# Injection products of a selective scan: 64-row diagonal blocks on two banks for all three TensorE groups

### Which function is being tuned?

```python
dt = jax.nn.softplus(jnp.einsum('blr,er->ble', dt_in, dtw) + dtb)
A = -jnp.exp(A_log)
def step(h, inp):
    dt_t, B_t, C_t, u_t = inp
    dA = jnp.exp(dt_t[..., None] * A)                          # decay
    h = dA * h + (dt_t * u_t)[..., None] * B_t[:, None, :] # injection
    return (h, jnp.einsum('ben,bn->be', h, C_t))            # sum over n of h * C
```

### Which lines change?

Groups 1, 2 and 3 all get their injection from TensorE by diagonals; nothing is scaled by ScalarE, and in the `STATE_ONLY` stage VectorE no longer multiplies the injection of group 1 (`inject_spread` falls away). A diagonal has 64 rows: one product takes 64 tokens of the contraction and makes 64 tokens of two states (128 columns). The rows 0 to 63 write to one bank of a pair of banks, the rows 64 to 127 to the other, and the two states lie in turn, so that VectorE reads a state with a stride of two elements over both banks. An injection waits for two scans of the step before and not for one, and is told for two states at once. The diagonals take half the space (three tiles of 128x1024 in place of two of 128x2048), and `BUFFERS` is 6. The small stores that write B on the diagonals move 4 neighbouring elements where they moved single ones. At the start VectorE makes three sets of diagonals in place of two, the first of them before its first injection.

```diff
-POOL_GROUP, SCALED_GROUP, DIAG_GROUPS = 0, 1, (2, 3)
+POOL_GROUP, DIAG_GROUPS = 0, (1, 2, 3)
+TILES = 2
+ROW = P // TILES
+PAIR = 2
+DIAG = NT * GROUP * ROW
-BUFFERS = 5
+BUFFERS = 6
+        def injected_by_pe(k, n):
+            if k % NG in DIAG_GROUPS:
+                return pairs[n // PAIR][:, n % PAIR::PAIR]
+            return slot[n][:]
+        def await_slot(engine, u, k, n):
+            before = GROUP * (step(u, k) - 1)
+            if before >= 0:
+                engine.wait_ge(scan_done, before + n // PAIR * PAIR + PAIR)
             def inject(u, k, states):
...
-                for n in states:
-                    made = GROUP * step(u, k) + n
-                    if g == SCALED_GROUP:
-                        pe.wait_ge(scaled_made, GROUP * (EC * outputs(u) + c) + n + 1)
-                    pe.wait_ge(scan_done, made - GROUP + 1)
-                    for t in range(NT):
-                        to = slot[n][:, t * P:(t + 1) * P]
-                        if g == SCALED_GROUP:
-                            i = pe.transpose(to, scaled[:, n * NT + t, :], ident[:])
-                        else:
-                            i = pe.matmul(to, dtuT[:, t, c * P:(c + 1) * P], diag_b[DIAG_GROUPS.index(g)][:, n * NT + t, :],
-                                          start=True, stop=True)
-                    i.then_inc(pe_inject_made, 1)
+                    for q in sorted({n // PAIR for n in states}):
+                        await_slot(pe, u, k, q * PAIR)
+                        for t in range(NT):
+                            for h in range(TILES):
+                                rows = slice(h * ROW, (h + 1) * ROW)
+                                to = slot[q * PAIR + h][:].rearrange("p (r b n) -> p b r n", b=NT, n=PAIR)[:, t]
+                                i = pe.matmul(to, dtuT[rows, t, c * P:(c + 1) * P], diag_of[rows, q, t], start=True, stop=True)
+                        i.then_inc(pe_inject_made, PAIR)
...
-            def scale_by_b(v, c):
...
-                elif by_vector(u, k) and states[0] == 0:
-                    inject_spread(u, k)
```

More of the change, by code:

```diff
@@ L107 @@
              "exact": 15.25, "dtu2": 15.75, "dtu3": 15.75},
-    "first": {"diagonals0": 1, "diagonals1": 1.75, "rest1": 17.25, "sum1": 17.5, "dtu1": 17.5, "dtu2": 17.75,
+    "first": {"diagonals1": 0.5, "diagonals2": 1.75, "rest1": 17.25, "sum1": 17.5, "dtu1": 17.5, "dtu2": 17.75,
               "dtu3": 18.5},
@@ L183, in by_pool @@
     return k % NG == POOL_GROUP
[L186 to L193, removed]
 def injections(u, k):
-    def kind(w, i):
-        return by_pool(i), by_vector(w, i)
-    return sum(kind(w, i) == kind(u, k) for w in range(u + 1) for i in range(STEPS if w < u else k + 1))
+    return sum(by_pool(i) == by_pool(k) for w in range(u + 1) for i in range(STEPS if w < u else k + 1))
 def saved_alike(j, k):
@@ L249, in sem @@
             return ctx.enter_context(nc.semaphore(name))
-        bank = [ctx.enter_context(nc.psum_tensor(f"bank{i}", [P, TOK], F32)) for i in range(8)]
+        pairs = [ctx.enter_context(nc.psum_tensor(f"bank{2 * q}{2 * q + 1}", [P, PAIR * TOK], F32)) for q in range(GROUP // PAIR)]
+        bank = [pairs[i // PAIR][:, i % PAIR * TOK:(i % PAIR + 1) * TOK] for i in range(GROUP)]
+        bank += [ctx.enter_context(nc.psum_tensor(f"bank{i}", [P, TOK], F32)) for i in range(GROUP, 8)]
         slot, ysum, work = bank[0:4], bank[4:6], bank[6:8]
-        diag_rows = nc.dram_tensor("diag_rows", [P * (DIAGONALS * GROUP * TOK + 1)], F32).ap()
+        diag_rows = nc.dram_tensor("diag_rows", [P * DIAGONALS * DIAG + GROUP * NT * ROW], F32).ap()
         bc_rows = [nc.dram_tensor(f"bc_rows{h}", [2 * STATES, TOK], F32).ap() for h in range(HALVES)]
         keep = Tiles(nc, ctx)
-        ident = keep.sb("ident", [P, P])
+        ident, ident_row = keep.sb("ident", [P, P]), keep.sb("ident_row", [P, ROW])
         carry_sb = keep.sb("carry", [P, EC * (TAPS - 1)])
@@ L293, in build @@
             late = Tiles(nc, place)
-            scaled = late.sb("scaled", [P, GROUP * NT, P])
             dt1, dtu1 = late.sb("dt1", [P, EC, TOK]), late.sb("dtu1", [P, EC, TOK])
@@ L305, in build @@
             dtuT = late.sb("dtuT", [P, NT, INNER])
-            diag_b = [late.sb(f"diag_b{i}", [P, GROUP * NT, P]) for i in range(DIAGONALS)]
-            b_columns = [late.sb(f"b_columns{h}", [P, GROUP * NT]) for h in range(HALVES)]
+            diag_b = [late.sb(f"diag_b{i}", [P, DIAG]) for i in range(DIAGONALS)]
             wout = late.sb("wout", [P, EC, DIM])
@@ L328, in build @@
             raw = [late.sb(f"raw{i}", [P, TOK]) for i in range(4)]
-        consts_made = sem("consts_made")
+        consts_made, ident_row_made = sem("consts_made"), sem("ident_row_made")
         x_loaded = [sem(f"x_loaded{h}") for h in range(HALVES)]
@@ L336, in build @@
         RING = NG
-        b_spread = scaled[:].rearrange("p (n t) x -> p n (t x)", t=NT)
         raw_loaded = [sem(f"raw_loaded{i}") for i in range(RING)]
@@ L349, in build @@
         rows_stored = sem("rows_stored")
-        spread_loaded, vector_inject_made = sem("spread_loaded"), sem("vector_inject_made")
-        columns_loaded, scaled_made = sem("columns_loaded"), sem("scaled_made")
         b_loaded, diag_b_loaded = sem("b_loaded"), [sem(f"diag_b_loaded{i}") for i in range(DIAGONALS)]
@@ L424, in buffer, with by_tile @@
             return hx[step(u, k) % BUFFERS]
+        def by_tile(tokens):
+            return tokens.rearrange("p (x b) -> p b x", b=NT)
+        def injected_by_pe(k, n):
[6 more added lines that the diff above has]
+                engine.wait_ge(scan_done, before + n // PAIR * PAIR + PAIR)
         def columns(k):
@@ L538, in load_b @@
                 sp.dma_start(*spread(b_all, bc_rows[v % 2][g * GROUP:(g + 1) * GROUP, :])).then_inc(b_loaded, 16)
[L540 to L556, removed]
             def store_zeros():
                 sp.wait_ge(diag_b_zero, 1)
-                rows = diag_rows[0:P * DIAGONALS * GROUP * TOK].rearrange("(p n) -> p n", p=P)
+                rows = diag_rows[0:P * DIAGONALS * DIAG].rearrange("(p n) -> p n", p=P)
                 for i in range(DIAGONALS):
-                    sp.dma_start(rows[:, i * GROUP * TOK:(i + 1) * GROUP * TOK], flat(diag_b[-1])).then_inc(zeros_stored, 16)
+                    sp.dma_start(rows[:, i * DIAG:(i + 1) * DIAG], diag_b[-1][:]).then_inc(zeros_stored, 16)
             def load_raw_pieces():
@@ L578, in store_diagonals @@
                         sp.wait_ge(diag_b_loaded[i], 16 * v)
-                at = diag_rows.rearrange("(p q) -> p q", p=P)[:, 0:DIAGONALS * GROUP * TOK]
-                at = at.rearrange("p (n b x) -> p n b x", b=NT, x=P)[:, :, :, 0]
+                width = DIAGONALS * DIAG
                 for i, g in enumerate(DIAG_GROUPS):
-                    rows = bc_rows[v % 2][g * GROUP:(g + 1) * GROUP, :].rearrange("n (b p) -> p n b", p=P)
-                    sp.dma_start(at[:, i * GROUP:(i + 1) * GROUP, :], rows,
-                                 allow_slow_non_contiguous=True).then_inc(diag_stored, 16)
+                    rows = bc_rows[v % 2][g * GROUP:(g + 1) * GROUP, :].rearrange("n (h r b) -> h r n b", h=TILES, r=ROW)
+                    for h in range(TILES):
+                        at = diag_rows[h * ROW * width:(h + 1) * ROW * width + GROUP * NT * ROW].rearrange("(r x) -> r x", r=ROW)
+                        to = at[:, i * DIAG:i * DIAG + GROUP * NT].rearrange("r (n b) -> r n b", b=NT)
+                        sp.dma_start(to, rows[h], allow_slow_non_contiguous=True).then_inc(diag_stored, 16)
             def load_diagonals(v, i):
-                sp.wait_ge(diag_stored, 16 * DIAGONALS * v)
+                sp.wait_ge(diag_stored, 16 * TILES * DIAGONALS * v)
                 if v > 0:
                     await_pe_injection(sp, v - 1, STEPS - NG + DIAG_GROUPS[i])
-                part = slice(i * GROUP * NT, (i + 1) * GROUP * NT)
-                rows = diag_rows[0:P * DIAGONALS * GROUP * TOK].rearrange("(p n x) -> p n x", p=P, x=P)
-                sp.dma_start(diag_b[i][:], rows[:, part, :]).then_inc(diag_b_loaded[i], 16)
+                rows = diag_rows[0:P * DIAGONALS * DIAG].rearrange("(p n) -> p n", p=P)
+                sp.dma_start(diag_b[i][:], rows[:, i * DIAG:(i + 1) * DIAG]).then_inc(diag_b_loaded[i], 16)
             def load_c(v, g):
@@ L616, in _ @@
                     load_wout(j)
+                load_b(u)
                 if u > 0:
-                    load_columns(u)
                     store_diagonals(u)
-                load_b(u)
                 load_c(u, 0)
-                if u == STATE_ONLY:
-                    load_spread()
                 if u > 0:
-                    load_diagonals(u, 0)
-                    load_diagonals(u, 1)
+                    for i in range(DIAGONALS):
+                        load_diagonals(u, i)
                 for g in range(1, NG):
@@ L713, in transpose_b @@
                 for t in range(NT):
```

(91 more changed lines are left out.)

### What does the profiler show before the change?

One profiled execution on the slowest core, in us unless ns is written; L12 is line 12 of the kernel. 1 busy time (PEld: TensorE's weight loads), 2 busy tenths in 40 slices (PEclk: granted clock), 3 DMA queues, 4 the chain that ended last, 5 costly groups with the idle time before them and its releaser, 6 DMA issues. The chain is left out here.

```text
span 1104.9 us, 16890 instructions; the slowest of 8 cores (1098.9 to 1104.9 us)
## 1 busy us (share of the span) xinstructions
PE 981.3 (89%) x6214; PEld 792.1 (72%) x6214; DVE 862.0 (78%) x948; ACT 780.3 (71%) x1514; POOL 562.6 (51%) x191
## 2 busy tenths in 40 slices
PE   5878989998999989999999889994859869899997
PEld 2467678866797678867887678854756458788886
DVE  3797699877978598778988598869988699985414
ACT  5876886788757986888867987877448697832431
POOL 1066558754676367754666477643642018890000
PEclk9899999998999899998999999997989689999999
DMA  6600147003430148002510247002474172076000
GB/s 178 171 23 1 4 74 227 13 1 42 128 102 1 23 77 236 1 3 40 169 60 1 23 115 198 1 3 39 154 238 143 22 180 88 9 251 191 1 1 21
DMA packets 66131, 89.84 MB, mean 81 GB/s; under 512 B 46400, under 2 KB 52800, under 8 KB 59264
## 3 DMA queue, kind: packets, MB, share of 16 engines
q1 hardware_dynamic: 62384, 77.20, 26.9%
q0 software_dynamic: 3664, 11.53, 3.3%
HBM read 85.58 MB, written 3.26 MB: 80 GB/s over the span
## 5 line engine op out<-in xcount | busy, mean ns | idle before, releaser
L1511 POOL TENSOR_TENSOR hx<-hx,c_all 128x2048 f32<-128x2048 f32 x84 | 382.1, 4551 | 101.2 <-DVE hx L1374 97.4
L807 PE MATMUL bank<-diag_b,dtuT 128*128 128x128 f32 x2048 | 271.1, 293 | 31.3 <-DVE hlast L1366 16.7
L807 PEld LDWEIGHTS bank<-diag_b,dtuT 128*128 128x128 f32 x2048 | 262.4, 208 | 50.6 <-issue 49.1
L1374 DVE TENSOR_TENSOR_SCAN hx<-hx,hlast,bank 128x512 f32<-128x512 f32 x192 | 230.5, 1260 | 51.6 <-PE bank L807 41.5
L1498 POOL TENSOR_TENSOR hx<-dtu,b_all 128x2048 f32<-128x2048 f32 x31 | 145.1, 4682 | 231.2 <-DVE hx L1402 94.0
L776 PE MATMUL bank<-ident,hx 128*128 128x128 f32 x1792 | 222.4, 279 | 15.1 <-POOL hx L1511 15.1
L776 PEld LDWEIGHTS bank<-ident,hx 128*128 128x128 f32 x1792 | 205.9, 144 | 29.5 <-POOL hx L1511 21.1
L1124 ACT ACTIVATE hx<-dt,aneg 128x512 f32<-128x512 f32 x336 | 213.6, 711 | 0.1
L1374 DVE TENSOR_TENSOR_SCAN hx<-hx,bank 128x512 f32<-128x512 f32 x144 | 165.0, 1201 | 51.0 <-PE bank L807 37.3
L1072 ACT ACTIVATE scaled<-dtuT,b_columns 128x128 f32<-128x128 f32 x448 | 133.8, 391 | 0.2
L1124 ACT ACTIVATE bank<-dt,aneg 128x512 f32<-128x512 f32 x112 | 74.7, 684 | 29.2 <-DVE hx L1374 29.0
(11 more groups left out here) (150 smaller groups left out, 1284.4 us busy)
## 6 DMA issues: line engine op xcount, KB each, us to landing
c_all<-bc_rows SPq DMA_DIRECT2D x28, 1024.0 KB, 11.5
diag_b<-diag_rows SPq DMA_DIRECT2D x14, 1024.0 KB, 6.9
b_all<-bc_rows SPq DMA_DIRECT2D x8, 1024.0 KB, 15.8
c_all<-h_dram SPq DMA_DIRECT2D x8, 1024.0 KB, 9.3
h_True<-h_dram POOLq DMA_DIRECT2D x2, 4096.0 KB, 21.3
win<-w_in_dram SPq DMA_DIRECT2D x4, 1024.0 KB, 12.0
c_all<-w_dram SPq DMA_DIRECT2D x3, 1024.0 KB, 10.3
w_True<-w_dram POOLq DMA_DIRECT2D x3, 1024.0 KB, 15.3
```

Of the source, the lines that this page charges most:

```text
L807: i = pe.matmul(to, dtuT[:, t, c * P:(c + 1) * P], diag_b[DIAG_GROUPS.index(g)][:, n * NT + t, :], start=True, stop=True)
L1374: dve.tensor_tensor_scan(buf[:, n, :], buf[:, n, :], slot[n][:], start, ALU.mult, ALU.add).then_inc(scan_done, 1)
L1511: pool.tensor_tensor(buffer(u, k)[:], buffer(u, k)[:], c_all[g][:], ALU.mult).then_inc(hc_pool, 1)
```

### How long did it take before?

| what | before |
|---|---|
| median of 3 runs | 1106.41 us (1105.83 to 1106.57) |
| the profiled execution, its own time | 1106.65 us |
| its span, slowest core | 1104.9 us |
| PE busy | 981.3 us (89%) |
| DVE busy | 862.0 us (78%) |
| ACT busy | 780.3 us (71%) |
| POOL busy | 562.6 us (51%) |
| products with the diagonals, PE L807, 2048 instructions | 271.1 us busy |
| scaling by B, ACT L1072, 448 instructions | 133.8 us busy |
| transposes of what was scaled, PE L805, 448 instructions | 61.8 us busy |
| first multiplication with C by DVE of a stage, and the same one of the next stage | starts at 404.43 and at 527.14 us |

### Faster or slower?

Change in run time: +8.5%.

The changed kernel is slower: 1208.59 us median of 4 runs, against 1106.22 us. In two of its runs the cores of one die ran at a lower clock than the others and took longer, so all comparisons go by the runs without that, here 1200.64 and 1200.98 us (middle 1200.8). The ratio is 1.0851, 95% interval 1.0833 to 1.0870.

A forecast was written before the change was run, and what follows sets the result against it. It took TensorE to bound the full stages, and VectorE after the change. 1106.4 us, less 48 for regained VectorE idle time, less 6 for the state-only stage, plus 2 for the start, gave 1054 us, range 1022 to 1098.

The forecast's parts named there:

- TensorE bounds the full stages: Full stages: TensorE is the busiest engine, 123.86 of 130 us, against VectorE's 108.02 and ScalarE's 101.90.
- the case without a gain from the halves: Former scaled group: 32 instructions in place of 16, 6.4 us more TensorE work a stage, 45 us in seven stages.
- ScalarE's relief: Full stages: ScalarE no longer scales a group and loses 4 x 4.78 = 19 us a stage.
- The 64-row halves run side by side "at half the cost: 1.85 us": Diagonal products: 32 instructions a group on disjoint row halves and different banks overlap, 1.85 us in place of 3.7.
- its strongest rival: Diagonal products: halves do not overlap, or strided reads cost what overlap saves; near 1150 us, slower overall given 0.18.
- TensorE relieved of 15.5 us a stage: Full stage of 122.7 us: cheaper diagonal products in four chunks take TensorE from 95% to about 83% busy.
- Waiting for two scans: Injections: waits for pairs of scans were one reason to count on only a third of VectorE's idle time; no own price.
- A third of VectorE's idle time regained, 48 us: Seven full stages: VectorE becomes the bound and regains a third of its 145 us idle time.
- State-only stage, 9 us of VectorE's work gone, 6 us of time: State-only stage: VectorE loses four multiplications of about 2.29 us, giving perhaps 6 us of time.
- start, 1 or 2 us: Kernel start: making diagonals earlier costs 1 or 2 us.
- If the halves gain nothing, the kernel ends near 1150 us: Full stages: without a gain, the former scaled group's extra instructions add 45 us; slower overall given 0.18.
- Clock, named as a smaller risk: TensorE's granted clock: 0.88 where it is less busy against 0.96; no time or chance of its own.

### Why was the prediction wrong?

It said 1054 us (1022 to 1098); the kernel took 1200.8 us. The main cause of the measured outcome is the layout of the diagonals in SBUF: TensorE reads 128 moving float32 elements that lie 16 or 64 bytes apart, and such a stream takes 220 ns in place of 112 ns. With the reads alone made contiguous the kernel took 1116.2 us, 85 us less. The second cause is that injections and decays wait for two scans in place of one: put into the kernel before by itself, this cost 34 us. Where cores 4 to 7 are named below, the number is the median of these four cores in the profiled execution; before, they took 1103.5 us, and in the changed kernel 1195.2.

- **TensorE bounds the full stages: right for the kernel before and for the changed one.** With all three groups made by 32 full-row instructions with contiguous reads, each state in its own bank and nothing scaled by ScalarE, cores 4 to 7 took 1140.9 us: 37 us more than before for a group that went from 16 to 32 instructions, with the other parts of the change (buffers, stores) in it. The prediction had priced that at 45 us for the case without a gain from the halves. ScalarE's relief came as forecast, 18.7 us a stage (96.81 to 78.08 us busy); what it bought was not measured by itself.
- **The 64-row halves run side by side "at half the cost: 1.85 us": this step failed.** That they run side by side was right: they start 7 to 10 ns apart. The cost was wrong, because a stream of strided reads takes twice as long, and the two factors of two cancel: a group of 32 instructions takes 3.78 us, where it took 3.74. Full-row products with the same strided reads took 3.67 us for 16 instructions (1.95 before), and the kernel 1451.5 us, so the stride costs in either mode. With contiguous reads the halves take 2.06 us for 32, tail included. The prediction named the strided read in its strongest rival and gave that too small a chance, though the rearranged pattern in the diff could be read. The Trainium skill, in "SBUF — State Buffer", section "Specifications (TRN2)", says that SBUF has lines of 16 bytes and that an access that crosses to a new line pays a penalty. The traces agree for TensorE's moving operand, with 220 against 112 ns; no other spacing was measured.
- **TensorE relieved of 15.5 us a stage: too large even with fast halves.** With contiguous reads its busy time in a stage fell from 116.30 to 108.66 us, 7.6 us. The prediction had nothing for the change between full rows and half rows, some 0.09 us each way at 135 blocks, which is about 3 us a stage.
- **Waiting for two scans was named and left inside an unpriced remainder: too small.** In the kernel before with this wait alone the time rose from 1106.3 to 1140.4 us. On core 3 TensorE's waits for scans in front of the diagonal products rose from 13.7 to 40.4 us, and VectorE's waits for these products from 77.1 to 113.5 us. In the new arrangement with full rows, undoing it saved 44 us (1184.6 to 1140.9 us on cores 4 to 7). A bank is used again each step; TensorE and VectorE both work in order. While TensorE waits for one more scan of 1.26 us it does neither the injection nor the work behind it, and afterwards VectorE waits for what was held up. A wait for a pair is a cost in the loop, even where the work stays the same.
- **A third of VectorE's idle time regained, 48 us: wrong.** Even with contiguous reads, where TensorE was busy for 108.66 us of a stage, the stage took 125.1 us against 122.7, and VectorE's waits for the products stood at 127.5 us in all, against 78.8. The prediction took a lower busy share for a shorter time. Of the 62 us from 1054 to 1116.2, the pair waits explain 34 as measured in the kernel before. They may cost more with half rows, where TensorE waited 58.9 us for scans against 14.5 before; that was not tested by itself. The other 28 us are not settled: TensorE also stood waiting in order for the normalised input (2.6 us in a stage, 0.4 before), the places of the woven work are still those of the old balance, and the granted clock was lower (below).
- **State-only stage, 9 us of VectorE's work gone, 6 us of time; start, 1 or 2 us.** The work went: VectorE's busy time fell from 862.0 to 852.9 us. From the last multiplication with C by VectorE ahead of that stage to the first behind it took 132.5 us before, 125.0 us with contiguous reads, and 137.8 us in the changed kernel, so no gain reached the changed kernel; which part of the 7.5 us is VectorE's, and which is TensorE's relief, was not tested apart. The first multiplication with C began at 51.1 us in place of 49.2, so the start cost what was forecast.
- **If the halves gain nothing, the kernel ends near 1150 us: too low.** That rival had the third group's doubling alone. On cores 4 to 7 the runs lead from 1103.5 us over plus 37 for the group on full-price diagonals, plus 44 for the pairs, and plus 11 for half-row mode with strided reads in place of full rows with contiguous ones, to the 1195.2 us of the changed kernel. These are the distances between runs, one after another, and another order could share them out in another way.
- **Clock, named as a smaller risk.** The mean granted share fell from 0.945 to 0.923 on cores 4 to 7, and in a full stage from 0.96 to 0.94. An estimate of its price, from two cores of one execution of the kernel before: 0.950 went with 1100.1 us and 0.943 with 1104.3, so 0.022 would be some 13 us. Whether the lower clock lengthened these runs or came with the waits was not isolated.

### What carries over to other kernels?

Before counting on products in separate row groups, check the access pattern of the moving operand: side by side gives a factor of two, and float32 elements 16 or 64 bytes apart take it back. So lay the data out for the read. The price of the more awkward store that this needs is not known from here: the runs with contiguous reads kept the old store and so injected other values than the scan needs. And where banks are handed back and forth between two engines that work in order, price the coarser handover by itself: waiting for two scans in place of one cost 34 us of 1106 with no work added.

### What was not expected of the hardware?

- Strided float32 reads of the moving operand (16 or 64 bytes apart): 220 ns for 128 columns in place of 112 ns, in full-row and in half-row mode.
- Strided reads of the stationary operand are almost hidden: the transposes of `dtu`, whose weights lie 16 bytes apart in the changed kernel, had a weight load of 212 ns in the median where it was 140, yet started 121 ns apart where it was 109.
- Strided writes by TensorE into a bank, two neighbouring elements of each eight: no cost. With strided reads the shortest instruction took 389 ns, and 390 with contiguous writes; with contiguous reads it took 271 ns with these gaps, and 272 in the kernel before, which writes contiguously. VectorE's scan with a stride of two over two banks: 1263 ns against 1260.
- A change between full-row and half-row products costs about 0.09 us each way: with half rows and contiguous reads the first half-row instruction starts 201 ns after the last full-row one at best (109 ns with full rows throughout), and the next full-row one 201 ns after the last half-row one (111 otherwise). The Trainium skill, "TensorEngine Tiling (Array Packing)", section "Key Properties", says that a change of tiling mode drains the engine; the traces agree, with these 0.09 us. 135 blocks with two changes each make an estimated 24 us of TensorE's time, but going from half rows with strided reads to full rows with contiguous ones, at the same cost a group, changed the kernel by 8 us only (1200.8 to 1192.5).
- The granted clock was lower with half rows: 0.921 to 0.936 on cores 4 to 7 of the three profiles with half rows, 0.937 to 0.964 of the five with full rows throughout. Its cause was not tested.
